# A loop over attention heads on TensorE, written out

**Profiler page.** How to read it: one execution, slowest core, us unless ns; L and a number is a source line. 1 busy time by engine, 2 the same in 40 slices (tenths; PEclk the granted TensorE clock), 3 DMA queues, 4 the chain that set the end, 5 groups by cost and what they waited for, 6 DMA issues and landing times. The chain is left out here.

```text
span 1638.8 us, 55135 instructions
## 1 busy us (share of the span) xinstructions
PE 1443.9 (88%) x22670; PEld 1351.2 (82%) x22671; DVE 1207.2 (74%) x1999; ACT 1057.6 (65%) x1296; POOL 147.8 (9%) x152
## 2 busy tenths in 40 slices
PE   7668898988988899898998458979999999999994
PEld 5568898988988899898998447968888888888883
DVE  5799998899898998998988877543444544454475
ACT  0288999999998999999999443423333433443331
POOL 0000000000000000000000043740000000000176
PEclk9979999999999999999999758998999999999997
DMA  8766454675566666564433095351111111111254
GB/s 296 260 238 242 174 217 167 236 262 206 214 219 230 245 217 243 192 232 151 154 110 110 27 287 216 122 218 49 51 40 50 51 51 38 51 51 49 67 160 148
DMA packets 118545, 259.76 MB, mean 159 GB/s; under 512 B 23441, under 2 KB 73874, under 8 KB 113362
## 3 DMA queue, kind: packets, MB, share of 16 engines
q1 hardware_dynamic: 111664, 239.94, 41.6%
q0 software_dynamic: 6144, 16.79, 3.2%
q10 hardware_dynamic: 546, 0.13, 0.0%
HBM read 191.68 MB, written 65.14 MB: 157 GB/s over the span
## 5 line engine op out<-in xcount | busy, mean ns | idle before, releaser
L331 PE MATMUL acc<-v_cur,masks 128*128 128x132 f16 x8192 | 752.0, 225 | 86.7 <-issue 29.1
L331 PEld LDWEIGHTS acc<-v_cur,masks 128*128 128x128 fp8e4 x8192 | 738.7, 100 | 96.7 <-issue 95.6
L407 ACT ACTIVATE masks<-s_cur,d_cur 128x1024 fp8e4<-128x1024 f32 x704 | 740.1, 1137 | 37.2 <-PE acc L333 37.1
L991 ACT ACTIVATE hf<-ps_h,b_sb 128x256 f32<-128x256 f32 x440 | 184.8, 471 | 385.6 <-PE ps_h L929 363.2
L333 PE MATMUL acc<-v_cur,x_sb 128*128 128x66 f16 x4096 | 377.6, 196 | 2.3 <-issue 2.3
L333 PE MATMUL acc<-v_cur,masks 128*128 128x66 f16 x4096 | 372.5, 195 | 5.0 <-issue 4.8
L333 PEld LDWEIGHTS acc<-v_cur,x_sb 128*128 128x128 fp8e4 x4096 | 367.8, 100 | 2.9 <-issue 2.9
L333 PEld LDWEIGHTS acc<-v_cur,masks 128*128 128x128 fp8e4 x4096 | 365.1, 99 | 2.8 <-issue 2.7
L946 PE MATMUL ps_y<-w_sb,hh 128*128 (+1 forms) x2640 | 304.4, 276 | 14.0 <-DVE hh L1053 14.0
L929 PE MATMUL ps_h<-xt,w_sb 128*128 128x256 f16 x2640 | 298.7, 273 | 1.1 <-ACT xt L979 1.1
L946 PEld LDWEIGHTS ps_y<-w_sb,hh 128*128 128x128 f16 x2640 | 259.6, 99 | 46.9 <-issue 7.9
(11 more groups left out here) (170 smaller groups left out, 793.6 us busy)
## 6 DMA issues: line engine op xcount, KB each, us to landing
stage<-adj_t SPq DMA_DIRECT2D x64, 1024.0 KB, 9.6
v_cur<-v_dram SPq DMA_DIRECT2D x30, 1056.0 KB, 4.9
wbuf<-w_all SPq DMA_DIRECT2D x36, 512.0 KB, 5.2
w_dram<-wbuf SPq DMA_DIRECT2D x36, 512.0 KB, 3.7
w_sb<-w_dram SPq DMA_DIRECT2D x9, 2048.0 KB, 12.5
s_cur<-s_dram SPq DMA_DIRECT2D x32, 512.0 KB, 6.3
xs<-xs_dram SPq DMA_DIRECT2D x53, 256.0 KB, 2.7
xs_dram<-zeros SPq DMA_DIRECT2D x26, 384.0 KB, 11.8
```

The costliest lines, as they stand in the source:

```text
L331: nc.tensor.matmul(acc_tile(q, it, 0, VW), m_ring[:, slot, it * P:(it + 1) * P], v_cur[:, q, j, :], start=(j == 0 and it % 3 == 0), stop=F ...
L407: nc.scalar.activation(m_ring[:, j % (RING * GJ), :], s_cur[:, q, :], ACT.Relu, bias=d_cur[:, q, 1, j:j + 1], scale=STEP, saturate=False). ...
L991: nc.scalar.activation(hf[:, f % 4, :], ps_h[f // 2][:, (f % 2) * SLOT:(f % 2 + 1) * SLOT], ACT.Relu, bias=bias, scale=XS / (XS * WS)).the ...
```

**Old kernel.**

| what | before |
| --- | --- |
| time, median of 3 runs | 1641.33 us (1637.85 to 1647.51) |
| profiled execution: time, span | 1640.5 us, 1638.8 us |
| PE busy in the span | 1443.9 us (88%) |
| VectorE (DVE) busy | 1207.2 us (74%) |
| ScalarE (ACT) busy | 1057.6 us (65%) |
| GpSimd (POOL) busy | 147.8 us (9%) |
| mean granted TensorE clock | 0.947 |
| queue q8, kind "instruction" | 163 packets, 2.67 MB |

**Reference program.**

```python
h = (x @ W_w.T + W_b).reshape(Bn, H, D)                      # 4096, 8 heads, 32
e = leaky_relu(s_src[:, None, :] + s_dst[None, :, :], 0.2)
e = jnp.where(adj[:, :, None] == 0, -1e9, e)
attn = softmax(e, axis=1)
h_prime = einsum('ijh,jhd->ihd', attn, h).reshape(Bn, H * D)
x = x + elu(h_prime)
```

**Patch.** PE's loops over blocks and heads become a loop of the generating program, so that all 32 heads stand in PE's instructions one after the other. Counts to wait for are constants in place of values computed from loop registers. The increment of the semaphore `settled` behind the waits of each group is left out, `comb_ok` is waited for ahead of the groups, and `hm_ok` once, for g = 1.

```diff
-    def settle(eng):
-
-        eng.sem_inc(S["settled"], 1)
...
-        def head(b, r, q, par):
-            g = b * H + 2 * r + q
-            pe.wait_ge(v_in[q], (b * (H // 2) + r) * 32 + 32)
-            if q:
+        for g in range(NB * H):
+            b, q = g // H, g % 2
+            pe.wait_ge(v_in[q], g // 2 * 32 + 32)
+            if g == 1:
                 pe.wait_ge(S["hm_ok"], 1)
+            pe.wait_ge(S["comb_ok"], g + 1)
             for n in range(NG):
-                if n == 0:
-                    pe.wait_ge(S["comb_ok"], g + 1)
                 pe.wait_ge(S["m_ready"], g * NG + n + 1)
-                settle(pe)
-                for jj in range(GJ):
-                    j = n * GJ + jj
+                for j in range(n * GJ, n * GJ + GJ):
                     slot = j % (RING * GJ)
                     for it in range(IT):
                         nc.tensor.matmul(acc_tile(q, it, 0, VW), m_ring[:, slot, it * P:(it + 1) * P], v_cur[:, q, j, :],
                                          start=(j == 0 and it % 3 == 0), stop=False, skip_group_check=True)
-                        last = nc.tensor.matmul(acc_tile(q, it, 2 * VC, VW), mask[par][:, j, it * P:(it + 1) * P], v_cur[:, q, j, 2 * VC:VW],
+                        last = nc.tensor.matmul(acc_tile(q, it, 2 * VC, VW), mask[b % 2][:, j, it * P:(it + 1) * P], v_cur[:, q, j, 2 * VC:VW],
                                                 start=False, stop=(j == NT - 1), skip_group_check=True)
                 last.then_inc(S["pe_done"], 1)
-
-        with pe.Fori(0, NB, 2) as b:
-            for par in range(2):
-                with pe.Fori(0, H // 2) as r:
-                    head(b + par, r, 0, par)
-                    head(b + par, r, 1, par)
```

**Predicted.** The prediction took ScalarE to bound the heads stage, with at most 37 us of idle time to gain; 7 us were kept back for the start and remaining halts, so 1641 - 30 = 1611 us, range 1602 to 1633.

**After the run.** The edit saved 2.4% of the run time.

The kernel after takes 1602.8 us (median of four runs, 1602.16 to 1604.01), the kernel before, run beside it, 1641.93 us. The ratio is 0.976, with a 95% interval of 0.9731 to 0.979: 39.1 us less.

What follows compares the result with a forecast made beforehand.

Steps and rivals of the forecast that it cites:

- ScalarE bounds the stage: Stage of the 32 heads: ScalarE's mask tiles take 727.5 of 821 us, with 37.2 us idle before them.
- the cap of 37 us: ScalarE in the heads: at most 37 us can be gained, since it then has no idle time left.
- one cluster in two heads: ScalarE's halts come about 52 us apart, once per turn of PE's inner loop; 3.65, 1.48 and 3.81 us were listed.
- the register counts and the 256 semaphore increments: PE's head loops: the change removes these along with the 16 turns; no separate size was given.
- the 22.9 us of PE's idle time put down to comb: PE before a pair's first matmul: 22.9 of 86.7 us idle, taken to be mostly the loop turns.
- a straight program of 32 heads is fed fast enough: PE between clusters runs 1,024 matmuls in straight line while ScalarE hardly halts, so instruction supply seems sufficient.
- The way to the slower side: Late instructions halt every head, 32 halts for 16: some 37 us more, 1678 us; chance of slower 0.05.
- the 7 us kept back for halts that would remain: Heads stage: 7 us left for the start and remaining halts, so a gain of 30 us was forecast.
- the best stretch of before: ScalarE's best 100 us in the kernel before: busy for 99.19 us, so about 99% was called reachable.
- the matmuls' clock would stay: PE in the heads: matmuls, their clock and the other engines' programs were said to stay; no size given.
- 16 turns: PE's loop over the heads: 16 halts assumed, with a mean of 2.3 us each (37.1 / 16).

Runs made afterwards that it cites:

- run 548: Not a run label: "run" is a verb here; the kernels with loops run 548 to 586 instructions more, by the heads of their pages.

**Why the prediction was right.**

The main cause: PE's 13 jumps back over a whole turn of the loop each halted it for 3.14 to 4.85 us, 50.8 us in sum. The ring of four groups filled, and ScalarE, whose mask tiles bound this stage, stood idle for 37.2 us. The halt is the fetch of instructions: in each one block of PE's instructions starts to be fetched, and PE goes on 2.9 to 3.3 us after that. Written out, no such jump is left: ScalarE idles for 1.4 us and the kernel takes 1602.8 us in place of 1641.93.

- That ScalarE bounds the stage and its idle time behind PE is what can be had: right. 37.2 - 1.4 = 35.8 us of ScalarE's idle time account for nearly all of the 36.5 us by which the span fell (1638.8 to 1602.3). The medians differ by 39.1, with an interval of some 34 to 44 us, so the cap of 37 us is not contradicted.
- That its halts, one cluster in two heads, belong to the turns of PE's loop and not to PE's work: right, and shown three ways. Where the loop is left without a jump, at 304 and 717 us, PE goes on after 0.2 us. With 16 heads in a turn, so that one jump is left, the kernel took 1608.2 us; with four heads in a turn and five jumps, 1621.6 us.
- That the register counts and the 256 semaphore increments would give something: not shown. The kernel with one jump keeps them all and has 85% of the gain (1640.12 - 1608.23 = 31.9 of 1640.12 - 1602.58 = 37.5 us). What is left of them is at most a few us.
- That the 22.9 us of PE's idle time put down to comb, VectorE's emptying of PSUM, were mostly turns: right. All six stand at jumps in the timeline, the comb that the program waits for there had been counted 23 us and more before, and no such wait is left.
- That a straight program of 32 heads is fed fast enough: right. After the change PE's waits without a releaser before the first matmul of a pair are 2.4 us. The way to the slower side, late instructions at every head, did not occur. 137 blocks of instructions were fetched in place of 163.
- The forecast gain was too low by 9 us: 30 us were forecast, 39.1 came, and 1602.8 us lies just inside the range of 1602 to 1633. The step that failed is the 7 us kept back for halts that would remain. Hardly any remained: ScalarE was busy for 717.93 of 720 us, 99.7%, where the forecast took 99% as reachable from the best stretch of before, which itself had a turn's end in it.
- A second step was wrong, in the same direction: that the matmuls' clock would stay. At 10 of the 13 halts PE also ran at a granted clock of 0.50, for 3.4 to 6.8 us each, and that went away with them (a mean of 0.97 became 1.00 from 160 to 880 us). Also, the forecast shared the idle time among 16 turns, but a loop doesn't jump after its last turn: there are 13 jumps, so a halt of ScalarE is worth 37.1 / 13 = 2.9 us and not 2.3.

What a jump costs is the fetch, not the jump. With 15 loops of two turns over a few instructions added to the written-out kernel, 15 jumps were taken, each left 0.36 to 0.46 us between the starts of two matmuls, and the time was 1602.6 us. The instruction queue counts with the far jumps alone: 163 blocks with 13, 147 with five, 141 with one, 137 with none and also 137 with the 15 near ones. That is 26, 10 and 4 blocks more than with none, of 2.67 MB / 163 = 16 KB each. Not all of them are the jumps': the kernels with loops also run 548 to 586 instructions more, by the heads of their pages. That is about two blocks (an estimate: the written-out kernel fetched 127 blocks from 100 to 925 us for 32,768 matmuls and weight loads of the heads, some 258 a block). So a far jump costs 24 / 13 = 1.8, 8 / 5 = 1.6 and some 2 blocks. The Trainium skill, in "Runtime: NRT & Kernel Launch", section "Instruction fetch mechanics", says that prefetch is purely sequential in blocks of 16 KiB and that a taken branch to a target outside of the pages held forces a fetch before execution goes on. By that rule, far jumps halt and near ones don't; the runs agree: a far jump on PE halted it for 3.1 to 6.1 us, a near one for under 0.3.

The loops of the feed-forward layer fit in as well. Their turns are some 200 PE instructions (104 matmuls with their weight loads), and from 1110 to 1510 us of the kernel before, full of such turns, the view of waits, which has all over 0.15 us, lists none of PE, and the queue fetched one block:

```profile
q8 instruction: 1, 0.02, 0.0%
```

Open: at which length of turn the fetch begins (only about 200 and over 2,000 instructions were seen), why the fetch begins 0.1 us after PE's last matmul at some jumps and up to 2.9 us after it at others, which is most of the difference between halts of 3.1 and 6.1 us (busy DMA engines were not tested), and the few us of counts and increments.

**What to carry to other kernels.**

On PE, a loop whose turn has thousands of instructions cost a halt of several us at each jump back (other engines were not tried); write it out, or make turns longer so that there are fewer jumps, while a short loop, here of some 200 instructions or fewer, can stay. Look for the halts at the loop's period in the timeline of the engine that bounds, not by the releaser that is named: it may be a later count that the program doesn't wait for there. Compare the count that it does wait for with the end of the halt. The gain is what the bound engine idles (here 37 us), not what the looping engine idles (here 50.8 at the jumps).

**What had not been expected of the hardware.**

A halt can be dearer than its length, since at 10 of 13 the granted clock fell to 0.50, which is 1.2 of 2.4 GHz, about when work started again. Stretches of the kernel before, around two jumps; the columns are length, busy us (count) of PE, PEld, VectorE, ScalarE and GpSimd, granted clock, DMA share, GB/s:

```profile
404.40:409.20 4.80, 0.23 (x7) 0.12 (x4) 4.80 (x9) 4.80 (x6) 0.00 (x0) 0.86 0.85 291
409.20:414.00 4.80, 4.80 (x59) 4.80 (x60) 1.13 (x3) 1.81 (x2) 0.00 (x0) 0.50 1.02 307
457.00:461.00 4.00, 0.55 (x14) 0.43 (x10) 4.00 (x8) 4.00 (x5) 0.00 (x0) 1.00 0.94 323
461.00:466.00 5.00, 3.58 (x79) 3.45 (x80) 4.68 (x10) 5.00 (x6) 0.00 (x0) 1.00 1.00 326
```

After the halt of 4.57 us that ended at 409.19, PE ran 59 matmuls in 4.80 busy us at 0.50 (81 ns each); after that of 3.45 us, which ended at 460.94, 79 in 3.58 us at 1.00 (45 ns each). The 59 at half clock thus cost 59 x 36 ns = 2.1 us more, and ScalarE's first halt behind them was 3.65 against 1.48 us, though PE's own halt was also 1.1 us longer there. A jump is not needed for it: in the kernel after the mean granted clock from 410 to 414 us was 0.57, behind a wait of PE for masks of 1.9 us, and ScalarE's only two halts at mask tiles, 0.48 us in sum, follow.

The times of these few runs also lie closer together without far jumps: 1602.16 to 1604.01 us with none and 1601.77 to 1603.86 with near ones, against 1633.86 to 1646.18 with 13, 1615.13 to 1626.4 with five and 1602.82 to 1611.28 with one.
